# Cross-attention on eight cores: values once a sample, queries in odd steps, a later mix, and the result on VectorE

**Profile.** One profiled execution on the slowest core, in us unless ns is written; L12 is line 12 of the kernel. 1 busy time (PEld: TensorE's weight loads), 2 busy tenths in 40 slices (PEclk: granted clock), 3 DMA queues, 4 the chain that ended last, 5 costly groups with the idle time before them and its releaser, 6 DMA issues.

```text
span 103.9 us, 3850 instructions; the slowest of 8 cores (103.2 to 103.9 us)
## 1 busy us (share of the span) xinstructions
PE 97.2 (94%) x1572; PEld 75.3 (72%) x1572; DVE 86.5 (83%) x139; ACT 86.0 (83%) x318; POOL 71.8 (69%) x54
## 2 busy tenths in 40 slices
PE   6999967998689999999999999999999999999990
PEld 6998745785477777777777777777777777778980
DVE  0226789895999999999999999999999999999951
ACT  0403599886599999999999999999999999997930
POOL 1015008579977799789978997899787678666810
PEclk9999999999999999999999999999999999999999
DMA  2989910000000000001000000010001000000010
GB/s 70 181 232 355 332 50 0 0 6 3 3 0 6 0 0 6 0 1 30 0 6 3 25 0 6 0 35 0 0 0 32 0 6 3 25 6 0 6 50 25
DMA packets 2753, 3.91 MB, mean 38 GB/s; under 512 B 432, under 2 KB 2224, under 8 KB 2736
## 3 DMA queue, kind: packets, MB, share of 16 engines
q1 hardware_dynamic: 2160, 3.15, 10.1%
q10 hardware_dynamic: 576, 0.53, 2.4%
HBM read 3.15 MB, written 0.52 MB: 35 GB/s over the span
## 4 chain that ended last, share of the span: by engine, by line
PE 78%; DVE 6%; POOL 6%; ACT 5%; issue 3%; POOLq 0%
PE score_banks L384 28%; PE acc_banks L401 27%; PE shared_banks L366 8%; PE shared_banks L254 7%; PE shared_banks L348 6%; ACT probs L467 4%; DVE neg_max L638 2%; POOL probs L771 2%; POOL probs L765 2%; POOL rstd L732 1%; DVE turned L666 1%; ACT t L498 1%; DVE xhat L605 1%; PE acc_banks L327 1%; PE shared_banks L293 1%
## 5 line engine op out<-in xcount | busy, mean ns | idle before, releaser
L765 POOL TENSOR_TENSOR probs<-probs,recip 128x1024 f32<-128x1024 f32 x30 | 56.7, 1893 | 17.2 <-DVE recip L644 17.2
L467 ACT ACTIVATE probs<-score_banks,neg_max 128x256 f32<-128x256 f32 x128 | 59.3, 490 | 0.7 <-DVE neg_max L638 0.6
L638 DVE TENSOR_REDUCE neg_max<-score_banks 128x4 f32<-128x1024 f32 x32 | 39.1, 1222 | 4.8 <-PE score_banks L384 4.0
L384 PE MATMUL score_banks<-ctx_sb,t 64*128 64x256 f32 x256 | 36.2, 401 | 1.5 <-ACT probs L467 1.4
L656 DVE STREAM_TRANSPOSE turned<-probs 128x1024 f32<-128x1024 f32 x30 | 36.6, 1219 | 1.1 <-POOL probs L765 1.1
L401 PE MATMUL acc_banks<-turned,v 128*64 128x128 f32 (+1 forms) x576 | 34.1, 266 | 0.2 <-DVE turned L666 0.2
L401 PEld LDWEIGHTS acc_banks<-turned,v 128*64 128x64 f32 x576 | 27.8, 137 | 7.1 <-issue 6.1
L467 ACT ACTIVATION_READ_ACCUMULATOR probs<-score_banks,neg_max 128x1 f32 x128 | 28.4, 222 | 0.0
L384 PEld LDWEIGHTS score_banks<-ctx_sb,t 64*128 64x128 f32 x256 | 22.4, 186 | 8.2 <-issue 5.0
L498 ACT ACTIVATE t<-shared_banks,d_col 128x256 f32<-128x256 f32 x26 | 11.1, 484 | 1.1 <-PE shared_banks L348 1.1
L520 ACT COPY v<-shared_banks 128x512 f32<-128x512 f32 x16 | 9.7, 609 | 2.2 <-PE shared_banks L366 2.0
(11 more groups left out here) (57 smaller groups left out, 39.1 us busy)
## 6 DMA issues: line engine op xcount, KB each, us to landing
ctx_sb<-ctx_rest SPq DMA_DIRECT2D x1, 896.0 KB, 9.2
x_sb<-x_rest SPq DMA_DIRECT2D x1, 768.0 KB, 7.3
out<-y SPq DMA_DIRECT2D x8, 64.0 KB, 1.6
x_res_sb<-x_res_rest SPq DMA_DIRECT2D x1, 384.0 KB, 4.5
wvo_sb<-wvo ACTq DMA_DIRECT2D x1, 256.0 KB, 5.5
wk_sb<-wk ACTq DMA_DIRECT2D x1, 128.0 KB, 3.0
x_res_sb<-x_res_first SPq DMA_DIRECT2D x1, 128.0 KB, 2.8
wq_sb<-wq ACTq DMA_DIRECT2D x1, 128.0 KB, 3.2
```

The lines of the kernel that those rows point to most:

```text
L384: mm = pe.matmul(score_banks[k % SCORE_SLOTS][:, o, K * half:K * half + K], t[r:r + C, s, BLOCKS * half + j, :, :], ctx_sb[r:r + C, s, :], ...
L467: ins = act.activation(probs[:, k % PROB_SLOTS, o, half, :], score_banks[k % SCORE_SLOTS][:, o, K * half:K * half + K], ACT.Exp, bias=neg_ ...
L638: dve.tensor_reduce(neg_max[:, k, :], score_banks[k % SCORE_SLOTS][:, :, :].rearrange("r o (t k) -> r (o t) k", t=2), AX.X, ALU.max, negat ...
L765: pool.tensor_tensor(rows, rows, recip[:, k, :].unsqueeze(2).broadcast_to([P, 4, K]), ALU.mult).then_inc(probs_ready, 1)
```

**Old kernel.**

| | before |
|---|---|
| time, median of 3 runs | 105.75 us (105.74 to 105.86) |
| profiled execution: its time, its span | 105.69 us, 103.9 us |
| TensorE busy (PE) | 97.2 us, 94% |
| VectorE busy (DVE) | 86.5 us, 83% |
| ScalarE busy (ACT) | 86.0 us, 83% |
| GpSimd busy (POOL) | 71.8 us, 69% |
| granted TensorE clock, mean of each core | 0.998 to 1.000 |
| spans of the eight cores | 103.2 to 103.9 us |
| chain that ended last | PE 78%, DVE 6%, POOL 6%, ACT 5% |

**Computes.**

```python
xn = (x - mean) * rsqrt(var + EPS) * gamma + beta      # mean and var over a whole sample, 64 x 256
q = Wq @ xn + bq                                       # 8 heads x 64 channels, 256 positions
k, v = split(Wkv @ context + bkv)                      # the same for the context
att = softmax(q * k * C**-0.5)                         # per head, 256 x 256
out = x + Wo @ concat_heads(att @ v) + bo
```

**Patch.** The values of a sample are projected in one block of 64 matmuls with one copy on ScalarE, in step 4s + 2, and no longer in two halves. Queries are projected in steps 3 and 4 and then in odd steps. The mix of a sample starts one step later, its first quarter ahead of that step's scores; the last two samples keep their places. The results of samples 0 to 5 are made by VectorE in one instruction straight from PSUM, in place of one on ScalarE and one on GpSimd. Step 3 has four filler matmuls where it had one, and step 4 has four where it had none.

```diff
@@ -53,7 +53,7 @@
 
 KEEP_BUSY = {"mean": 10, "variance": 2, "weights": 3, "qk": 1}
 
-STEP_FILLERS = {0: 3, 1: 3, 2: 3, 3: 1}
+STEP_FILLERS = {0: 3, 1: 3, 2: 3, 3: 4, 4: 4}
 
 GAMMA, BETA, BO, BQ, BV = 0, 1, 2, 3, 3 + HP
 VECTORS = 3 + 2 * HP
@@ -64,20 +64,18 @@
 
 FIRST_QUERY_ITEMS = 4
 
-VALUE_ITEMS = [(s, j) for s in range(B) for j in range(2)]
-VALUE_STEPS = ([1, 2] + [4 * s + 1 + 2 * j for s in range(1, B - 2) for j in range(2)]
-               + [4 * B - 7, 4 * B - 6, 4 * B - 5, 4 * B - 4])
+VALUE_STEPS = [1] + [4 * s + 2 for s in range(1, B - 2)] + [4 * B - 7, 4 * B - 5]
 
 
 def query_item(i):
 
-    n = {3: 0}.get(i, (i - 2) // 2) + FIRST_QUERY_ITEMS
-    return n if (i == 3 or (i >= 4 and i % 2 == 0)) and n < len(QUERY_ITEMS) else None
+    n = {3: 0, 4: 1}.get(i, (i - 1) // 2) + FIRST_QUERY_ITEMS
+    return n if (i in (3, 4) or (i >= 5 and i % 2 == 1)) and n < len(QUERY_ITEMS) else None
 
 
 def value_items(i):
 
-    return [n for n, step in enumerate(VALUE_STEPS) if step == i]
+    return [s for s, step in enumerate(VALUE_STEPS) if step == i]
 
 
 SHARED_ORDER = [("query", 2)]
@@ -144,7 +142,7 @@
         turned = sb("turned", [P, 2, 2, KB, 2, BLOCKS, QB])
 
         v = sb("v", [P, B, KB, 2, C])
-        y_biased = sb("y_biased", [P, 2, QH])
+        y_biased = sb("y_biased", [P, QH])
         y = sb("y", [P, B, QH])
 
         score_banks = [pb(f"score_banks_{i}", [P, 2, BANK]) for i in range(SCORE_SLOTS)]
@@ -193,6 +191,7 @@
         probs_ready, last_divided, last_probs_ready = sem("probs_ready"), sem("last_divided"), sem("last_probs_ready")
         turned_ready, mixed = sem("turned_ready"), sem("mixed")
         y_biased_ready, y_ready, last_y_ready = sem("y_biased_ready"), sem("y_ready"), sem("last_y_ready")
+        second_last_y_ready = sem("second_last_y_ready")
 
         first, rest = slice(0, PAIR), slice(PAIR, B)
         NORMS = ((0, first), (1, rest))
@@ -206,9 +205,9 @@
             eng.wait_ge(t_even_copied, part + 1)
             eng.wait_ge(t_odd_copied, part + 1)
 
-        def wait_value_copied(eng, n):
-
-            eng.wait_ge(v_copied, n + 1)
+        def wait_value_copied(eng, s):
+
+            eng.wait_ge(v_copied, s + 1)
 
         def wait_shared_free(eng, item):
 
@@ -227,8 +226,10 @@
         @block.sync
         def _(sync):
             def store(s):
-                if s < B - 1:
+                if s < B - 2:
                     sync.wait_ge(y_ready, s + 1)
+                elif s == B - 2:
+                    sync.wait_ge(second_last_y_ready, 1)
                 else:
                     sync.wait_ge(last_y_ready, 1)
                 sync.dma_start(out[:, s, :], y[:, s, :]).then_inc(stored, 16)
@@ -349,20 +350,19 @@
                                    start=True, stop=True)
                 mm.then_inc(t_summed, 1)
 
-            def project_values(n):
-
-                s, j = VALUE_ITEMS[n]
+            def project_values(s):
+
                 pe.wait_ge(u_ready, 1)
-                wait_shared_free(pe, ("value", n))
+                wait_shared_free(pe, ("value", s))
                 if s == 0:
                     pe.wait_ge(ctx_first_loaded, 16)
                 else:
                     pe.wait_ge(ctx_rest_loaded, 16)
-                for i in range(KB // 4):
+                for i in range(KB // 2):
                     for hp in range(HP):
                         for b in range(2):
                             r = C * b
-                            kb = KB // 2 * j + 2 * i + b
+                            kb = 2 * i + b
                             mm = pe.matmul(shared_banks[QB * hp:QB * hp + QB, b, P * i:P * i + P],
                                            ctx_sb[r:r + C, s, QB * kb:QB * kb + QB], u[r:r + C, hp, :, :],
                                            start=True, stop=True)
@@ -391,9 +391,9 @@
                     pe.wait_ge(last_turned, 2 + parts[-1])
                 else:
                     pe.wait_ge(turned_ready, BLOCKS * s + steps.stop)
-                wait_value_copied(pe, 2 * s + (1 if parts[-1] > 0 else 0))
+                wait_value_copied(pe, s)
                 if parts[0] == 0 and steps.start == 0 and s >= 2:
-                    pe.wait_ge(y_biased_ready, s - 1)
+                    pe.wait_ge(y_ready, s - 1)
                 for part in parts:
                     o, first_block = part // 2, KB // 2 * (part % 2)
                     for kb in range(first_block, first_block + KB // 2):
@@ -422,6 +422,10 @@
             project_queries(2)
             project_queries(3)
             for i in range(STEPS + 1):
+
+                s, part = divmod(i - BLOCKS - 1, BLOCKS)
+                if 0 <= s < B - 2 and part == 0:
+                    mix(s, slice(0, BLOCKS), [part])
                 if i + 2 < STEPS:
                     scores(i + 2)
                 if i == 0:
@@ -438,17 +442,17 @@
                     sum_spreads(*NORMS[1])
                 if query_item(i) is not None:
                     project_queries(query_item(i))
-                s, part = divmod(i - BLOCKS, BLOCKS)
-                if i < STEPS - 3:
-                    if s >= 0:
-                        mix(s, slice(0, BLOCKS), [part])
+                if 0 <= s < B - 2 and part > 0:
+                    mix(s, slice(0, BLOCKS), [part])
+                if i == STEPS - 4:
+                    mix(B - 2, slice(0, BLOCKS), [0])
                 elif i == STEPS - 3:
                     mix(B - 2, slice(0, BLOCKS), [1, 2])
                 elif i == STEPS - 2:
                     mix(B - 2, slice(0, BLOCKS), [3])
                 elif i == STEPS - 1:
                     mix(B - 1, slice(0, BLOCKS // 2), [0, 1, 2, 3])
-                else:
+                elif i == STEPS:
                     mix(B - 1, slice(BLOCKS // 2, BLOCKS), [0, 1])
                     mix(B - 1, slice(BLOCKS // 2, BLOCKS), [2])
                     mix(B - 1, slice(BLOCKS // 2, BLOCKS), [3])
@@ -514,19 +518,15 @@
                     ins = act.activation(rows, rows, ACT.Copy, scale=recip[:, k, g:g + 1])
                 ins.then_inc(last_probs_ready, 1)
 
-            def copy_values(n):
-                s, j = VALUE_ITEMS[n]
-                act.wait_ge(v_summed, n + 1)
-                act.copy(v[:, s, KB // 2 * j:KB // 2 * (j + 1), :, :].rearrange("r (i b) o c -> r b i (o c)", b=2),
-                         shared_banks[:, :, 0:2 * P].rearrange("r b (i x) -> r b i x", i=2)).then_inc(v_copied, 1)
+            def copy_values(s):
+                act.wait_ge(v_summed, s + 1)
+                act.copy(v[:, s, :, :, :].rearrange("r (i b) o c -> r b i (o c)", b=2),
+                         shared_banks[:, :, :].rearrange("r b (i x) -> r b i x", i=KB // 2)).then_inc(v_copied, 1)
 
             def add_output_bias(s):
-                if s == 0:
-                    act.wait_ge(out_bias_ready, 1)
-                if s >= 2:
-                    act.wait_ge(y_ready, s - 1)
+                act.wait_ge(out_bias_ready, 1)
                 act.wait_ge(mixed, s + 1)
-                act.activation(y_biased[:, s % 2, :], acc[s % 2][:, 0:QH], ACT.Identity, bias=out_bias[:, 0:1]
+                act.activation(y_biased[:, :], acc[s % 2][:, 0:QH], ACT.Identity, bias=out_bias[:, 0:1]
                                ).then_inc(y_biased_ready, 1)
 
             act.dma_start(wk_sb[:, :, :], wk).then_inc(wqk_loaded, 16)
@@ -548,8 +548,6 @@
                     copy_queries(query_item(i))
                 for n in value_items(i):
                     copy_values(n)
-                if i >= 2 * BLOCKS and i % BLOCKS == 0:
-                    add_output_bias(i // BLOCKS - 2)
             for o in range(2):
                 divide_last(o)
             add_output_bias(B - 2)
@@ -675,11 +673,14 @@
                               probs[:, k % PROB_SLOTS, o, :, :].rearrange("r h (b k) -> r h b k", k=QB)[:, :, blocks, :]
                               ).then_inc(last_turned, 1)
 
-            def last_result():
-                s = B - 1
+            def result(s):
                 dve.wait_ge(mixed, s + 1)
-                dve.scalar_tensor_tensor(out=y[:, s, :], in0=acc[s % 2][:, 0:QH], scalar=out_bias[:, 0:1],
-                                         in1=x_res_sb[:, s, :], op0=ALU.add, op1=ALU.add).then_inc(last_y_ready, 1)
+                ins = dve.scalar_tensor_tensor(out=y[:, s, :], in0=acc[s % 2][:, 0:QH], scalar=out_bias[:, 0:1],
+                                               in1=x_res_sb[:, s, :], op0=ALU.add, op1=ALU.add)
+                if s < B - 1:
+                    ins.then_inc(y_ready, 1)
+                else:
+                    ins.then_inc(last_y_ready, 1)
 
             dve.wait_ge(x_res_first_loaded, 16)
             channel_moments(range(PAIR))
@@ -713,6 +714,8 @@
                     sample_variance(*NORMS[1])
                 if i == 2:
                     output_bias()
+                if i >= 2 * BLOCKS and i % BLOCKS == 0:
+                    result(i // BLOCKS - 2)
```

(9 more changed lines are left out.)

**Outcome.** Run time went up by 2.2%.

The changed kernel takes 108.18 us (median of 4 runs, 107.37 to 108.82) against 105.81 us (105.74 to 105.89) for the kernel before, run beside it: a ratio of 1.022, 95% interval 1.014 to 1.030. So it is 2.4 us slower, and its runs also lie 1.45 us apart, where those of before lie 0.15 us apart.

The account below looks back on a forecast made before the run. TensorE and ScalarE, both full in the middle, were taken to bound the step. Shape changes -1.6, start +1.0 and waits +0.25 summed to -0.35 us, so 105.4 us was predicted, range 104.6 to 106.3.

Parts of the forecast that it names:

- +1.0 us for the first steps: First steps: added fillers and sample 0's values made whole in step 1, less small waits that vanish, lose 1.0 us.
- -1.35 for the rest: After the start: -1.6 us from fewer changes of matmul shape over six samples, +0.25 us for waits between exponentials and scores.
- TensorE and ScalarE are both full in the middle, and both get shorter: Middle steps: TensorE busy 10.40 and ScalarE 10.38 of 10.40 us a sample; both must get shorter for the step to.
- the half microsecond a sample that was put: ScalarE, each sample: one value copy in place of two and no output bias, estimated at half a microsecond less.
- Seven changes of matmul shape a sample in place of ten save 0.27 us, 1.6 in all: TensorE, each sample: three fewer changes of tile shape at 0.09 us each save 0.27 us, some 1.6 over six samples.
- 0.2 to 0.3 for uneven score blocks: Score blocks at distances from 1.4 to 3.2 us: 0.2 to 0.3 us allowed for waits between exponentials and scores.
- The start costs 1.0 us, most of it for the four fillers of step 4: First steps: 1.0 us lost, with step 4's four fillers costing about 1.2 us on TensorE before small waits that vanish.
- The 0.3 us of the prediction for it: Step 1: sample 0's values, whole and ahead of the sum of spreads, make xhat perhaps 0.3 us later.
- The fillers of step 3 cost nothing, since they lie in a wait: Step 3: the fillers fall into the 1.43 us in which TensorE waited for xhat and cost nothing.
- The strongest way to the other side: Rival: VectorE full, each sample waits 0.15 us before scores, start costs 1.3 us; time 106.3 us; no separate chance given.
- 10.13 us: TensorE's predicted new time for one sample of the middle, with VectorE about level at 10.1 us.

**Why the prediction was wrong.**

The prediction was 105.4 us, slightly faster, with 106.3 as its upper bound; the measured time is 108.18 us against 105.81. The main cause, of the 2.4 us and of the miss, is two costs that its sum left out. The larger is at the very end: the seven added fillers lengthen TensorE's program, and a 13th block of 16 KB of code is loaded while the last store runs. With the same filler time in fewer instructions the kernel took 107.27 us, 0.9 less, with 12 loads, and the end of the span took 2.31 to 2.45 us on every core in place of 2.34 to 3.93; the kernel before with seven tiny matmuls more, none of which delayed a step, rose from 105.88 to 106.40 us and had 13 loads. The second is one stall of 0.95 us ahead of the scores of step 29: with the copy of sample 6's values put behind the exponentials of step 27 the stall was 0.21 us and the time 107.48 us, 0.7 less.

The prediction's sum was +1.0 us for the first steps, -1.35 for the rest and nothing for the end of the span. Measured were +1.19 up to the scores of step 11, -0.12 from there on, and 1.3 outside the work.

Point by point:

- **TensorE and ScalarE are both full in the middle, and both get shorter.** Right, though ScalarE by less than the half microsecond a sample that was put: it went from 10.38 to 10.16 us busy in a stretch of 10.40, and from 86.0 to 83.5 in the whole execution, 0.3 us a sample.
- **Seven changes of matmul shape a sample in place of ten save 0.27 us, 1.6 in all, less 0.2 to 0.3 for uneven score blocks.** Right in mechanism, too large in sum. A sample takes 10.21 us where it took 10.41. By the rows, values in one block save 0.12 us (1.08 in place of two times 0.60) and two mix quarters in a row save 0.15 (1.90 in place of two times 1.03), while 0.06 goes back where scores follow the queries (0.59 in place of 0.53), since there they wait for ScalarE: they start 0.15 us behind the exponentials that free their bank, the distance that the stalled scores have too. But the gain was multiplied by six samples, and only the four from step 11 to step 27 had it, 0.78 us. From step 27 to step 31 the kernel with the late copy took 10.65 us against 10.74 before, 0.09 less, and the changed kernel with its stall took 11.40.
- **The start costs 1.0 us, most of it for the four fillers of step 4.** The size was near (1.19 us by step 11), the cause wrong. With the seven fillers taken out the scores of step 11 came at 24.52 us behind those of step 3, against 24.55: they fill a wait. With the mix back at its old place they came at 23.74, so the later mix costs 0.8 us there. The scores of step 8 wait for exponentials anyhow, and a quarter of the mix that used to fill this wait now comes behind it. The other 0.4 us goes with the values of sample 0 in one block ahead of the sum of spreads, which comes 3.24 us behind the scores of step 3 where it came 2.75: the scores of step 6 come 0.36 us later in the changed kernel and in every variant that kept this block. The 0.3 us of the prediction for it was right; no run tried that block by itself.
- **So is the later mix a loss?** Up to step 27 it is even: 0.8 us lost in the start, 0.7 to 0.8 us won in four samples (10.21 against 10.39 with the mix early). With the mix early the whole kernel took 106.76 us, but that also took away the stall and the 13th load.
- **Nothing was said of the last value blocks.** This is the step of the prediction that failed inside the work: it carried the middle's gain on to the end and put nothing for a stall. The pattern of the middle has queries or a mix quarter around each value block. At step 25 it has neither: TensorE goes from scores to values to scores, ScalarE waits 0.87 us for the values and copies for 1.02, and the exponentials behind that copy are what TensorE needs next. The prediction summed engine times and didn't lay out the order of ScalarE at the place where the pattern ends.
- **The fillers of step 3 cost nothing, since they lie in a wait.** Right for the steps, wrong for the kernel, and the step that failed outside the work: the seven fillers together were priced by TensorE's time alone. They lengthen the code, which costs time at the end. They also help to hold the clock: without the added ones TensorE waited 1.83 us and five of eight cores fell to a mean granted clock of 0.966 to 0.984, for a stretch at 1.2 GHz behind that wait, and the kernel took 108.09 us although the end took at most 2.42 us. With them the wait was 1.18 us, and in the profiled execution no core's clock fell behind it.
- **The strongest way to the other side: each sample waits 0.15 us for exponentials, and VectorE is full.** What a sample lacks to 10.13 us is 0.08. VectorE, at 10.19 us of 10.40, didn't limit the middle: ScalarE waited for its row maxima once from 41 to 83 us, for 0.4 us. What releases every second score block is ScalarE.

The parts add up so: the work 1.07 us longer (the stall included), the code load about 0.9, and some 0.3 us between the end of the span and the time of the execution (2.02 to 2.17 us over its four runs, 1.79 before). Together 2.3 of 2.4 us. The last part was not tried by itself. The changed kernel and all five versions of it have this longer time (1.92 to 2.17 us), and in their traces a code transfer of 8 KB comes after the end of the span (at 107.60 us on core 0 of the changed kernel). The kernel before and its version with seven tiny matmuls more have none there and keep 1.76 to 1.84 us. That the one explains the other is likely, not shown. Since the intervals are wide (1.014 to 1.030 for the changed kernel, 1.009 to 1.021 with the shorter fillers), the 0.9 us rests as much on the eight cores' ends as on the times. It also hides something: with the shorter fillers the work was 0.3 us longer on six cores, so the load in the changed kernel may cost more than 0.9, while in the kernel before it cost 0.5.

**What to carry to other kernels.**

Lay out the order of each engine at the places where a steady pattern begins and ends, not only in the middle: a copy that fits between two exponentials in one step stands ahead of a needed one in another. Work that is moved later must be counted where it used to fill a wait. And before instructions are added, even in idle time, see when the last block of code is loaded and what runs beside it, and whether they are also what keeps the clock up.

**What the runs showed of the hardware.**

- **Code loading reaches the time.** The Trainium skill, in "Runtime: NRT & Kernel Launch", section "Instruction fetch mechanics", says that instruction memory is refilled in blocks of 16 KiB, 256 instructions, and that this is mostly hidden. The traces agree with the size (each of the 12 or 13 transfers of queue 8 is 16 KB; those of queue 14 are 8 KB). Up to the last store they agree with the hiding; there it ends. A transfer takes 0.9 to 2.1 us, and the last store, when it shared that time, landed up to 1.5 us late; on the two cores where the transfer was over first it was not late. The count goes with the length of TensorE's program: 12 transfers in the kernels with 3239 to 3251 of its instructions in the trace, 13 in those with 3267 and 3275. The slowest core is another in nearly every run of the changed kernel, and its runs spread over 1.45 us, so the load is the likely reason for the spread.
- **A small loss in the middle came with some shorter programs.** With the seven fillers left out seven of eight cores (with the late copy besides all eight), and with the fillers in fewer instructions six of eight, took 0.3 us longer in the sample from step 19 to step 23. With the fillers left out it is in one score block, which took 1.45 us:

```profile
69.05 1.45 PE L384 MATMUL score_banks<-ctx_sb,t 64*128 64x256 f32 x8
```

  With the short fillers it is just ahead of that block. It begins at nearly the same count of TensorE's instructions in both kernels, at the 1977th and the 1979th in the trace, although the fillers left out put the work four instructions further on in the one than in the other. That points to the program's code and not to the work; no run shows more, and the cause stays open.
